# Softmax divided by its sums before the transposes, V's copies on two engines, K's weights in two loads

## The edit

The exponentials of each pair of heads are summed, and multiplied in place by the reciprocal of the sums, before TensorE transposes them; the transposes of the reciprocals, their copies and the multiplication of the output go away, and the attention's output is copied by ScalarE, its last part by VectorE. V's projection is split and put among the second half's query projection, and its copies to the layout of the attention are made by ScalarE (batch 1) and VectorE (batch 0). One opening of the score banks, with a mask of 512 columns, serves both halves. K's weights come in two loads, and V's behind the third load of the query weights. One half of a context unit is rounded by VectorE, not ScalarE, and TensorE takes both halves of it ahead of the last unit. The widening of the int8 weights on GpSimd waits for the last probabilities. The sums of the output weights' rows are dealt out in another order.

```diff
-        maskb = sb("maskb", [P, G, T], BF16)
+        maskb = sb("maskb", [P, A * G, T], BF16)
...
-        PTP = [bank[2], bank[4]]
-        CTP, RIP = [[bank[0], bank[1]], [bank[3], bank[5]]], [bank[6], bank[7]]
-        WOP = [bank[0], bank[1], bank[6]]
+        PTP = [[bank[0], bank[6]], [bank[2], bank[4]]]
+        CTP = [[bank[1], bank[0]], [bank[3], bank[5]]]
+        WOP = [bank[0], bank[6], bank[7]]
...
-            sp.dma_start(wk[:, :, :], wk_in).then_inc(s_wk, 16)
+            for c in range(2):
+                ks = slice(4 * c, 4 * c + 4)
+                sp.dma_start(wk[:, ks, :], wk_in[:, ks, :]).then_inc(s_wk[c], 16)
...
-                if c == 1:
+                if c == 2:
                     sp.dma_start(wv[:, :, :], wv_in).then_inc(s_wv, 16)
...
-            quantise_second(KT - 2, slice(0, E))
+            quantise_second(KT - 2, LAST_PIECES[0])
...
+            def take_attention(a, x):
+                act.wait_ge(s_c, a + 1)
+                nc.scalar.activation(cT[:, 4 * a + x:4 * a + 4:2, :],
+                                     CTP[a][x][:, 0:2 * P].rearrange("p (m t) -> p m t", m=2), ACT.Copy).then_inc(s_cT, 1)
+
+            def take_values():
+                act.wait_ge(s_v, 1)
+                act.wait_ge(s_nw, 8)
+                toks = slice(T, 2 * T)
+                for x in (1, 0):
+                    nc.scalar.activation(v2[x * T:(x + 1) * T, 1 - x, :], VP[toks, 0:2 * P], ACT.Copy,
+                                         scale=rs[toks, 1, 4:5]).then_inc(s_v2, 1)
...
             take_queries(0)
-            act.wait_ge(s_v, 1)
-            act.wait_ge(s_nw, 8)
-            for b in range(B):
-                toks = slice(b * T, (b + 1) * T)
-                for x in range(2):
-                    nc.scalar.activation(v2[x * T:(x + 1) * T, b, :], VP[toks, 0:2 * P], ACT.Copy,
-                                         scale=rs[toks, 1, 4:5]).then_inc(s_v2, 1)
-            sum_wo(0)
             exponent(0, 0)
+            sum_wo(0, 0)
             exponent(0, 1)
+            sum_wo(1, 1)
             take_pT(0, 0)
             take_pT(0, 1)
-            take_inverse(0)
-            for k in (2, 3, 4):
-                sum_wo(k)
+            take_values()
             take_queries(1)
-            sum_wo(5)
+            take_attention(0, 0)
+            take_attention(0, 1)
+            sum_wo(2, 2)
             exponent(1, 0)
+            sum_wo(3, 4)
             exponent(1, 1)
+            sum_wo(4, 5)
             take_pT(1, 0)
             take_pT(1, 1)
-            take_inverse(1)
+            take_attention(1, 0)
...
+            pool.wait_ge(s_p, 4)
             for piece in WIDEN[:3]:
...
+            quantise(1, KT - 2, LAST_PIECES[1])
...
-            def inverse_sums(a):
-                for j in range(2):
-                    dve.wait_ge(s_exp, 2 * a + j + 1)
-                    nc.vector.tensor_reduce(rsum[:, a, 2 * j:2 * j + 2], eS[:, a, 2 * j:2 * j + 2], AX.X,
-                                            ALU.add).then_inc(s_sum, 1)
-                dve.wait_ge(s_sum, 2 * a + 2)
-                nc.vector.reciprocal(rinv[:, a], rsum[:, a]).then_inc(s_inv, 1)
-                dve.wait_ge(s_inv, a + 1)
-                by_head = rinv[:, a].rearrange("p r i -> p i r").unsqueeze(3).to_broadcast([P, G, R, DH])
-                nc.vector.tensor_copy(rinvX[:, a, :].rearrange("p (i r d) -> p i r d", i=G, d=DH),
-                                      by_head).then_inc(s_rX, 1)
-
-            def normalise(a):
-                dve.wait_ge(s_c, a + 1)
-                dve.wait_ge(s_rip, a + 1)
-                for x in range(2):
-                    nc.vector.tensor_tensor(cT[:, 4 * a + x:4 * a + 4:2, :],
-                                            CTP[a][x][:, 0:2 * P].rearrange("p (m t) -> p m t", m=2),
-                                            ripS[:, a, x:G:2, :], ALU.mult).then_inc(s_cT, 1)
+            def probabilities(a, j):
+
+                n = 2 * a + j + 1
+                dve.wait_ge(s_exp, n)
+                nc.vector.tensor_reduce(rsum[:, a, 2 * j:2 * j + 2], eS[:, a, 2 * j:2 * j + 2], AX.X,
+                                        ALU.add).then_inc(s_sum, 1)
+                dve.wait_ge(s_sum, n)
+                nc.vector.reciprocal(rinv[:, a, 2 * j:2 * j + 2], rsum[:, a, 2 * j:2 * j + 2]).then_inc(s_inv, 1)
+                dve.wait_ge(s_inv, n)
+                e4 = eS[:, a, 2 * j:2 * j + 2]
+                nc.vector.tensor_tensor(e4, e4, rinv[:, a, 2 * j:2 * j + 2].unsqueeze(3).to_broadcast([P, 2, G, T]),
+                                        ALU.mult).then_inc(s_p, 1)
+
+            def take_values():
+                dve.wait_ge(s_v, 1)
+                toks = slice(0, T)
+                for x in (0, 1):
+                    nc.vector.tensor_scalar(v2[x * T:(x + 1) * T, x, :], VP[toks, 0:2 * P], rs[toks, 1, 4:5], None,
+                                            ALU.mult).then_inc(s_v2d, 1)
+
+            def take_last_attention():
+                dve.wait_ge(s_c, 2)
+                nc.vector.tensor_copy(cT[:, 5:KT:2, :],
+                                      CTP[1][1][:, 0:2 * P].rearrange("p (m t) -> p m t", m=2)).then_inc(s_cTd, 1)
 
             shift(0, 0)
             shift(0, 1)
-            inverse_sums(0)
-            row_sum(1)
-            normalise(0)
+            probabilities(0, 0)
+            probabilities(0, 1)
             dve.wait_ge(s_q, 2)
             rotate(2, QP[1][:, :], qr[:, HALF:E], rot[:, HALF:E], 16)
+            take_values()
+            row_sum(3)
+            shift(1, 0)
+            shift(1, 1)
+            probabilities(1, 0)
+            probabilities(1, 1)
             row_sum(6)
             row_sum(7)
-            shift(1, 0)
-            shift(1, 1)
-            inverse_sums(1)
-            normalise(1)
+            take_last_attention()
...
-                nc.tensor.matmul(SCO[r][:, 0:2 * P], identb[:, :], maskb[:, :, :].rearrange("p i t -> p (i t)"),
+                nc.tensor.matmul(SCO[r][:, :], identb[:, :], maskb[:, :, :].rearrange("p i t -> p (i t)"),
                                  start=True, stop=False, skip_group_check=True)
...
-                                last = nc.tensor.matmul(SCO[r][toks, i * T:(i + 1) * T], qT[rows, 4 * a + i, toks],
+                                last = nc.tensor.matmul(SCO[r][toks, (G * a + i) * T:(G * a + i + 1) * T], qT[rows, 4 * a + i, toks],
                                                         kT[rows, a, toks], start=False, stop=True,
...
-                pe.wait_ge(s_exp, 2 * a + j + 1)
+                pe.wait_ge(s_p, 2 * a + j + 1)
...
-            pe.wait_ge(s_wk, 16)
+            pe.wait_ge(s_wk[0], 16)
             for j, (k, n) in enumerate(PIECES[0:2]):
                 pe.wait_ge(s_nT, j + 1)
                 project(KP[:, 0:2 * P], lambda k: wk[:, k, :], k, k + n)
+            pe.wait_ge(s_wk[1], 16)
             pe.wait_ge(s_nT, 3)
             project(KP[:, 0:2 * P], lambda k: wk[:, k, :], 4, KT).then_inc(s_k, 1)
             pe.wait_ge(s_wq[0], 16)
@@ -906,48 +919,45 @@
             for a in range(A):
                 last = nc.tensor.transpose(KTP[:, a * P:(a + 1) * P], kr[:, a * P:(a + 1) * P], ident)
             last.then_inc(s_kt, 1)
-            pe.wait_ge(s_wv, 16)
-            project(VP[:, 0:2 * P], lambda k: wv[:, k, :], 0, KT).then_inc(s_v, 1)
-
+            pe.wait_ge(s_wq[2], 16)
+            queries(1, 0, 3)
             pe.wait_ge(s_rk, 2)
             transpose_queries(0)
-            pe.wait_ge(s_wq[2], 16)
-            queries(1, 0, 1)
+            pe.wait_ge(s_wv, 16)
+            values(0, 2)
             pe.wait_ge(s_kT, 1)
             pe.wait_ge(s_qT, 1)
             scores(0)
-            queries(1, 1, 4)
-            transpose_exp(0, 0)
+            queries(1, 3, 4)
             pe.wait_ge(s_wq[3], 16)
             queries(1, 4, 5)
+            values(2, 4)
+            queries(1, 5, 7)
+            transpose_exp(0, 0)
+            queries(1, 7, KT).then_inc(s_q, 1)
+            values(4, 5)
             transpose_exp(0, 1)
-            queries(1, 5, 6)
-            transpose_inverse(0)
-            pe.wait_ge(s_v2, 2 * B)
+            values(5, KT).then_inc(s_v, 1)
+            pe.wait_ge(s_rk, 3)
+            transpose_queries(1)
+            pe.wait_ge(s_v2, 2)
+            pe.wait_ge(s_v2d, 2)
             attend(0)
-            queries(1, 6, KT).then_inc(s_q, 1)
+            pe.wait_ge(s_qT, 2)
+            scores(1)
 
             pe.wait_ge(s_cT, 2)
             for c in range(2):
                 pe.wait_ge(s_wo[c], 16)
-            output(0, 1, 0, 2)
-            output(0, 2, 0, 1)
-            pe.wait_ge(s_rk, 3)
-            transpose_queries(1)
-            for r in range(R):
-                open_scores(r)
-            output(0, 2, 1, 2)
-            pe.wait_ge(s_qT, 2)
-            scores(1)
-            output(0, 1, 2, 4)
-            output(0, 2, 2, 3)
+            output(0, 1, 0, 4)
```

(61 more changed lines are left out.)

## What the kernel has to compute

```python
def reference(x, ctx_4096, ...):
    x = x + xattn(layernorm(x), ctx_4096, ...)   # both sides rounded to 8 bits, then one matmul
    x = x + attn(layernorm(x), Wq, Wk, Wv, Wo)
    return x + ffn(layernorm(x), ...)            # int8 weights, scales, bias and LoRA

def attn(x, Wq, Wk, Wv, Wo):                     # H = 32 query heads, HKV = 8, DH = 32, G = 4
    q = (x @ Wq.T).reshape(b, t, H, DH).transpose(0, 2, 1, 3)
    k = (x @ Wk.T).reshape(b, t, HKV, DH).transpose(0, 2, 1, 3)
    v = (x @ Wv.T).reshape(b, t, HKV, DH).transpose(0, 2, 1, 3)
    q = q * cos + _rotate_half(q) * sin
    k = k * cos + _rotate_half(k) * sin
    scores = einsum('bhgtd,bhkd->bhgtk', q.reshape(b, HKV, G, t, DH), k) / math.sqrt(DH)
    attn = softmax(where(causal, scores, finfo.min), axis=-1)
    out = einsum('bhgtk,bhkd->bhgtd', attn, v)
    return out.transpose(...).reshape(b, t, E) @ Wo.T
```

## The kernel as it stood

| | before |
|---|---|
| time, median of 3 runs | 87.0 us (87.0 to 87.03) |
| the profiled execution's own time | 87.01 us |
| its span in the trace | 85.2 us |
| TensorE matmul busy | 73.2 us (86%) |
| VectorE busy | 54.5 us (64%) |
| ScalarE busy | 32.5 us (38%) |
| GpSimd busy | 23.1 us (27%) |
| chain that ended last | PE 63%, DMA 21%, DVE 6% |

### One profiled run, no edit

One profiled execution on the slowest core, in us unless ns is written; L12 is line 12 of the kernel. 1 busy time (PEld: TensorE's weight loads), 2 busy tenths in 40 slices (PEclk: granted clock), 3 DMA queues, 4 the chain that ended last, 5 costly groups with the idle time before them and its releaser, 6 DMA issues.

```text
span 85.2 us, 1376 instructions
## 1 busy us (share of the span) xinstructions
PE 73.2 (86%) x543; PEld 44.9 (53%) x544; DVE 54.5 (64%) x113; ACT 32.5 (38%) x57; POOL 23.1 (27%) x17
## 2 busy tenths in 40 slices
PE   0029679997889999999999999999899999999950
PEld 0013053552355785446866555466478747788840
DVE  4488999996457656005407994898963327667870
ACT  2400441000485681001059749742649802460000
POOL 7990049900000005992000000079910000000000
PEclk9999999999999999999999999999999999999999
DMA  2899999999999999999999999950000000000032
GB/s 15 317 399 427 423 431 427 411 427 425 387 427 431 383 436 404 427 404 427 415 413 417 410 398 357 387 214 23 0 0 0 8 0 0 0 0 0 8 136 102
DMA packets 5878, 22.83 MB, mean 268 GB/s; under 512 B 624, under 2 KB 2288, under 8 KB 4208
## 3 DMA queue, kind: packets, MB, share of 16 engines
q1 hardware_dynamic: 5584, 22.68, 66.6%
q10 hardware_dynamic: 288, 0.07, 0.4%
HBM read 22.22 MB, written 0.52 MB: 267 GB/s over the span
## 4 chain that ended last, share of the span: by engine, by line
PE 63%; DMA 21%; DVE 6%; SPq 4%; ACT 2%; issue 1%; ACTq 0%
PE bank L798 25%; DMA raw<-ctx_dram 21%; PE bank L872 13%; PE bank L966 9%; PE bank L761 3%; SPq L300 3%; PE bank L825 2%; PE bank L836 2%; DVE ctxq L632 2%; DVE rmax L630 2%; ACT ctxq L364 1%; PE bank L849 1%; PE bank L814 1%; PE bank L857 1%; PE bank L882 1%
## 5 line engine op out<-in xcount | busy, mean ns | idle before, releaser
L872 PE MATMUL bank<-raw,turned 128*128 128x512 f32 (+2 forms) x48 | 15.3, 455 | 0.0
L798 PE MATMUL bank<-wq,nT 128*128 128x512 f32 x32 | 14.9, 599 | 0.0
L562 DVE TENSOR_SCALAR ctxq<-raw,sc,par 128x1024 uint8<-128x1024 f32 (+1 forms) x15 | 12.3, 869 | 3.0 <-DMA raw<-ctx_dram 1.8
L761 PE MATMUL bank<-ctxq,shift_parts 128*64 128x512 f16 (+1 forms) x72 | 10.4, 374 | 1.1 <-DVE ctxq L562 0.8
L736 PE MATMUL bank<-warmb 128*128 128x512 bf16 x13 | 5.9, 610 | 6.0 <-DVE stats L528 5.9
L872 PEld LDWEIGHTS bank<-raw,turned 128*128 128x128 f32 x48 | 8.6, 190 | 4.6 <-issue 4.0
L798 PEld LDWEIGHTS bank<-wq,nT 128*128 128x128 f32 x32 | 5.7, 190 | 5.1 <-issue 4.7
L364 ACT ACTIVATE ctxq<-raw,par,sc 128x256 uint8<-128x256 f32 (+1 forms) x5 | 3.4, 726 | 9.5 <-DMA raw<-ctx_dram 9.3
L761 PEld LDWEIGHTS bank<-ctxq,shift_parts 128*64 128x64 f16 x72 | 3.8, 114 | 5.9 <-DVE ctxq L562 2.6
L761 PE MATMUL bank<-ctxq,q1T 128*64 128x512 f16 (+1 forms) x36 | 6.7, 369 | 0.0
L455 POOL TENSOR_SCALAR x0r<-xs,rowsum 128x1024 f32<-128x1024 f32 x1 | 5.1, 5136 | 5.4 <-DVE rowsum L575 5.4
(11 more groups left out here) (118 smaller groups left out, 118.0 us busy)
## 6 DMA issues: line engine op xcount, KB each, us to landing
raw<-ctx_dram SPq DMA_DIRECT2D x7, 1024.0 KB, 12.3
wq<-wq_dram SPq DMA_DIRECT2D x4, 1024.0 KB, 22.2
raw<-wo_dram SPq DMA_DIRECT2D x4, 1024.0 KB, 22.1
raw<-ctx_last_dram SPq DMA_DIRECT2D x2, 512.0 KB, 19.4
wk<-wk_dram SPq DMA_DIRECT2D x1, 1024.0 KB, 21.5
wv<-wv_dram SPq DMA_DIRECT2D x1, 1024.0 KB, 21.0
raw<-qwT_dram SPq DMA_DIRECT2D x1, 1024.0 KB, 21.7
xs<-x_dram SPq DMA_DIRECT2D x1, 512.0 KB, 3.7
```

The lines of the kernel that those rows point to most:

```text
L562: nc.vector.tensor_scalar(to[:, cols], ctx_words(b, k, cols), sc[:, 1:2], par[:, Z2:Z2 + 1], ALU.mult, ALU.add).then_inc(s_u8, 1)
L761: last = nc.tensor.matmul(XP[j][toks, at:at + c1 - c0], lhsT(toks), ctxq[:, at0 + c0:at0 + c1], start=(k == 0 and n == 0), stop=(k == KT - ...
L798: last = nc.tensor.matmul(dst, nT[:, k, :], weight(k), start=(k == 0), stop=(k == KT - 1))
L872: last = nc.tensor.matmul(WOP[j][:, 0:n], cT[:, k, :], wo_row[:, k, row0:row0 + n], start=(k == 0), stop=(k == KT - 1))
```

## On the chip

Faster: a run takes 1.5% less time than it did.

The changed kernel takes 85.64 us (median of 4 runs, 85.58 to 85.81) against 87.0 us: a ratio of 0.9846, 95% interval 0.9829 to 0.9863. That is 1.36 us less. The profiled execution took 85.58 us, with a span of 83.8 us (85.2 us before).

A forecast was written before the change was run, and what follows sets the result against it. TensorE was taken to bound the kernel from the query projections to the last attention. 87.0 us less 1.37 us of removed work plus 0.4 us of new waits gave about 86.0 us, range 85.4 to 86.7 us.

The forecast's parts named there:

- The removed work: Query projections to last attention: reciprocals' transposes (0.44 and 0.60 us) and second score-bank opening (0.44 us) leave TensorE; 1.37 us net.
- exposed quarter of the wider opening: Single score-bank opening, twice as wide: three of four matmuls stand in a wait for the mean, leaving about 0.11 us exposed.
- The 0.4 us given back: After 43 us, TensorE's waits for VectorE and ScalarE grow from about 1.1 to some 1.5 us, costing 0.4 us.
- the 1.8 us that I had laid out: Ahead of the transposes, per pair of rows: reduction 0.73 us, reciprocal 0.25 us, multiplication 0.69 us on VectorE, about 1.8 us.
- The scores' earlier start: First half: scores start about 0.8 us earlier and projections fill the gap, largely paying for VectorE's added work.
- The later widening touches nothing that ends last: GpSimd's later widening of the int8 weights was claimed to affect nothing that ends last; no time was given to it.
- The strongest way to the other side: Both halves: VectorE's 3.3 us of multiplications and extra reciprocals show by more than half as TensorE waits; 87.4 us; slower: 0.10.
- The front: Before K's projection: K's second load and split context rounding touch nothing that ends last; the last context piece sets the start.

## Review

### Why the prediction was right, and what it had not seen

**The outcome.** 86.0 us was predicted, with 85.4 to 86.7 us as the range; 85.64 us was measured, against 87.0 us before. The direction and the main mechanism were right; one term of the sum was not.

**The main cause** is TensorE work that left the chain: two groups of four transposes and one opening of the score banks, 3 x 0.44 = 1.32 us. In the stretch from the end of K's transposes to the first output matmul behind the second attention, 25.83 us became 24.50 us, 1.33 us less, while what is left of it beside TensorE's work stayed at 1.47 and 1.46 us. The kernel before with nothing but the reciprocals' transposes, copies and the division taken out ran in 85.92 us, 1.08 us less. The same work put back into the changed kernel brought it to 86.71 us; 0.98 us of that is to be seen in its chain, and not 1.32 us, since the first four transposes fell into a wait for V's copies and cost nothing.

**The removed work** was put at 1.37 us net: 1.48 us out and 0.11 us in, for an exposed quarter of the wider opening. Both were a little off. Of the second group's 0.60 us, 0.16 us was a wait, and the wider opening added nothing, since VectorE's copies of the transposed input were waited for in any case (from the last context piece to K's projection, 3.78 us before and 3.77 us after).

**The 0.4 us given back** is the step that failed: it was 0.0 us, and without it the sum is 87.0 - 1.32 = 85.68 us. I had counted 1.1 us of waits for VectorE and ScalarE before and 1.5 us after; by the traces they were about 0.9 us and at most 1.0 us. The rest, about 0.5 us in either kernel, is no such wait: steps directly behind the scores or an attention stand in the chain about 0.19 us longer than their prices, with the multiplications or without. The places were wrong too. I had put about 0.35 us each on the transposes, the rotated queries and the first attention. The transposes of the first half waited 0.11 us, those of the second half and the rotated queries not at all, the first attention 0.67 us for V's copies, and 0.20 us stood at the copies of the last attention, which I had not counted. A pair's sum, reciprocal and multiplication took 1.64 us ahead of the transposes (57.77 to 59.41 us), not the 1.8 us that I had laid out. With the multiplications left out the changed kernel ran in 85.55 us, and its chain was 0.11 us shorter: that is what they cost.

**The scores' earlier start** was counted as what largely pays for VectorE's longer chain. No run shows that by itself. With V's projection back in one piece ahead of the scores, and the first attention ahead of the second half's query transposes, the changed kernel took 86.9 us, 1.26 us more, nearly the whole gain of 1.36 us, although TensorE did the same work. But the first half's transposes did not wait for VectorE there either: its last multiplication was done at 50.97 us, and they started at 51.56 us. What came late was the end of the second query projection. VectorE's rotation started at 51.77 us and not at 50.16 us, and only the first attention was left to fill its 2.1 us. In the changed kernel the last four of V's eight steps stand behind that projection and are the filler; I had not named this.

**"The later widening touches nothing that ends last"** was the miss that the number hides. It is true only of where the casts now are. With GpSimd's wait for the last probabilities removed, and nothing else, the kernel took 87.33 us, 1.69 us more, slower than before the change. Each multiplication of exponentials by reciprocals has both inputs in SBUF, and beside GpSimd's casts the two of the second half took 1.64 and 1.43 us, not 0.69 us. The kernel before had its casts in the same stretch (56.62 to 62.2 us) without harm, as far as the trace shows: VectorE's two subtractions there kept their 0.69 us, and its steps read PSUM or had one input. The change brought in the instruction that collides, and the wait that keeps it from colliding. I sized the multiplication by an undisturbed subtraction and so got the right number without having seen why it holds; that was luck.

The trace fits a hold for the length of a whole cast: the first multiplication started at 58.71 us, inside the cast that had begun at 57.91 us and, at 1.89 us, ended at about 59.8 us, and it ended about 0.55 us later, at 60.35 us. The second multiplication, from 61.21 us, ended at 62.64 us, 0.54 us after the end of the last cast at 62.10 us. The Trainium skill, in "SBUF — State Buffer", section "Who interferes with whom", says that a VectorE instruction with two SBUF inputs contends with a GpSimd instruction that reads SBUF, and that a reduction or an instruction with one SBUF input outside the two-port modes does not. The traces agree, with 1.64 and 1.43 us for the one kind and an unchanged 0.69 and 0.68 us for the others.

**The strongest way to the other side** was that VectorE becomes the longer chain, with 87.4 us. It did not come about, but it is what happens without the wait on GpSimd (87.33 us), and by another mechanism than the one I gave.

**The front** (context rounding, K's two loads) was taken as worth nothing. The changed kernel with the old front ran in 85.8 us (85.53 to 86.13), which overlaps, and its chain from the last context piece to K's projection is the same 3.78 us.

**Left open.** The single opening of the banks was not tried alone in the kernel before. There the second opening stood while ScalarE copied the transposed queries, so that some of its 0.44 us may have been a wait in another form. Putting four such matmuls back into the changed kernel, ahead of the second scores, cost 0.54 us.

### What to carry to other kernels

On an engine with hardly any gaps, take a ledger of the stretch, work and waits apart, for the kernel before as well as for the one you imagine: new waits are only a loss against the waits that are already there. When an order is changed, ask what fills each fixed delay of another engine; here an order that keeps four of V's steps for the time of the rotation was worth 1.26 us, about as much as the work saved, against one that does all of V first. When VectorE gets an instruction with two SBUF inputs, look at once at what GpSimd does in those microseconds, and hold it back if it has slack; here one wait decided between 85.64 and 87.33 us.

### What the runs showed of the hardware that was not expected

- VectorE's multiplication of 128x512 with both inputs in SBUF took 0.69 us alone, and 1.64 and 1.43 us beside GpSimd's casts of 128x2048. The collision works both ways: the slowest of those three casts took 2.35 us, the others 1.89 us. A subtraction with one input in PSUM, a reduction and a reciprocal of eight columns kept their times.
- VectorE's addition of a column to 128x1024 in SBUF took 0.75 us before and 1.11 us after, from 66.11 us, where the last cast runs beside it until 66.67 us. It ended 0.55 us after the cast. It was not on the chain.
- Four mask matmuls of 256 columns took 0.44 us in the kernel before and 0.54 us between the attention and the scores of the changed one.
